# Identity products on TensorE in the norms and the scan's head, and a second output product one step later

### What does this kernel compute?

```python
def _gn(v, G=32, eps=1e-5):
    B_, H_, W_, C_ = v.shape
    g = v.reshape(B_, H_, W_, G, C_ // G)
    m = jnp.mean(g, axis=(1, 2, 4), keepdims=True)
    s = jnp.var(g, axis=(1, 2, 4), keepdims=True)
    return ((g - m) / jnp.sqrt(s + eps)).reshape(v.shape)
...
# layer 1, the scan's own input and what stands behind the scan
delta = jax.nn.softplus(dts + dt_projs_bias[None, :, :, None])
def step(h, inp):
    u_l, d_l, B_l, C_l = inp
    dA = jnp.exp(d_l[..., None] * A)
    dBu = d_l[..., None] * B_l[:, :, None, :] * u_l[..., None]
    h = dA * h + dBu
    y = jnp.sum(h * C_l[:, :, None, :], axis=-1)
    return (h, y)
...
mu = jnp.mean(y, axis=-1, keepdims=True)
var = jnp.mean(jnp.square(y - mu), axis=-1, keepdims=True)
y = (y - mu) * jax.lax.rsqrt(var + 1e-05) * out_norm_w + out_norm_b
y = y * jax.nn.silu(z)
return jnp.einsum('bhwd,cd->bhwc', y, out_proj_w)
...
x = x + _L0_conv_ref(_gn(x), ...)
x = x + _L1_conv_ref(_gn(x), ...)
x = x + _L2_conv_ref(_gn(x), ...)
x = x + _L3_conv_ref(_gn(x), ...)
```

### What was edited?

`keep_busy` multiplies the identity by itself n times into a PSUM bank that nobody reads. It is called in the group norm (3 or 24 times before the first matmul's wait, 9 times behind the second matmul) and, for the scan's first block only, before the waits of `subtract` (10), of the second and third `delta_of` (14 each) and of the first two `turn` (14 each). In `finish_scan` TensorE and VectorE take one step more, and the second half of the output product and its addition are done one step later, for block s - 2, ahead of the variance's matmul and of "scale".

```diff
+def keep_busy(m, bank, n):
+
+    for _ in range(n):
+        m.nc.tensor.matmul(m.ps[:, bank, 0:128], m.ident[:, :], m.ident[:, :], start=True, stop=True)
...
 # group_norm
         def _(pe):
+            keep_busy(m, 2, 3 if have_stats else 24)
             pe.wait_ge(stats_done, 1)
             nc.tensor.matmul(m.ps[0:P, 0, 0:NH], m.group[:, :], dev, start=True, stop=True).then_inc(mean_mm, 1)
             pe.wait_ge(var_in, 1)
             nc.tensor.matmul(m.ps[0:P, 1, 0:NH], m.group[:, :], dev, start=True, stop=True).then_inc(var_mm, 1)
+            keep_busy(m, 2, 9)
...
 # selective_scan, TensorE: subtract(b), delta_of(b, t), turn(b, j)
+                if b == 0:
+                    keep_busy(m, 0, 10)
                 pe.wait_ge(at["mid_out"], b + 1)
...
                 else:
+                    if b == 0:
+                        keep_busy(m, 0, 14)
                     pe.wait_ge(at["sp_act"], 5 * (N2 * b + t))
                     pe.wait_ge(at["sp_dve"], N2 * b + t)
...
+                if b == 0 and j <= 0:
+                    keep_busy(m, 0, 14)
                 if j < 0:
...
 # finish_scan
-        return [bound(s - 1 + i, do) for i, do in enumerate(two)]
+        return [bound(s - len(two) + 1 + i, do) for i, do in enumerate(two)]
...
         def _(pe):
-            for s in range(NT + 1):
-                out, norm = at_step(s, pe, at, out_tensor, norm_tensor)
+            for s in range(NT + 2):
+                last, out, norm = at_step(s, pe, at, out_tensor, out_tensor, norm_tensor)
                 norm("mean")
                 out("z", 0)
                 out("z", 1)
                 out("z", 2)
+                last("out", 1)
                 norm("var")
                 out("out", 0)
-                out("out", 1)
...
         def _(dve):
             ln.constants().then_inc(at["filled"], 1)
-            for s in range(NT + 1):
-                out, norm = at_step(s, dve, at, out_vector, norm_vector)
+            for s in range(NT + 2):
+                last, out, norm = at_step(s, dve, at, out_vector, out_vector, norm_vector)
                 norm("xn")
                 norm("centre")
+                last("add", 1)
+                norm("scale")
                 out("add", 0)
-                norm("scale")
-                out("add", 1)
```

### Where does the old version spend its time?

How to read it: one execution, slowest core, us unless ns; L and a number is a source line. 1 busy time by engine, 2 the same in 40 slices (tenths; PEclk the granted TensorE clock), 3 DMA queues, 4 the chain that set the end, 5 groups by cost and what they waited for, 6 DMA issues and landing times. The chain is left out here.

```text
span 27390.9 us, 304850 instructions
## 1 busy us (share of the span) xinstructions
PE 25258.5 (92%) x87136; PEld 12645.3 (46%) x87136; DVE 23233.1 (85%) x22896; ACT 21214.6 (77%) x39944; POOL 21095.0 (77%) x9545
## 2 busy tenths in 40 slices
PE   7999879999799997999979998899988999889998
PEld 4455434554345543455434554445544455444554
DVE  6799867998679986799867998679986799867998
ACT  4799757997579975799757997579975799757997
POOL 3799736997369973699737997379973799737997
PEclk8999989999899998999989999899998999989999
DMA  0122101221012210122101221012210122101221
GB/s 8 46 63 63 49 6 46 63 63 49 6 46 63 63 49 6 46 63 63 49 6 46 63 63 49 6 47 63 63 50 4 48 63 63 49 4 48 63 63 50
DMA packets 797070, 1246.55 MB, mean 46 GB/s; under 512 B 220832, under 2 KB 238112, under 8 KB 792096
## 3 DMA queue, kind: packets, MB, share of 16 engines
q1 hardware_dynamic: 795360, 1226.47, 15.5%
HBM read 1159.03 MB, written 67.11 MB: 45 GB/s over the span
## 5 line engine op out<-in xcount | busy, mean ns | idle before, releaser
L1603 PE MATMUL ps<-arena,ident 128*128 128x512 f32 x24576 | 11420.9, 596 | 2.8 <-DVE arena L1438 1.8
L1426 DVE TENSOR_TENSOR_SCAN arena<-arena,ps 128x512 f32<-128x512 f32 x7680 | 9266.2, 1265 | 98.5 <-ACT arena L1789 57.6
L1979 POOL TENSOR_TENSOR arena<-arena 128x1536 f32<-128x1536 f32 x1920 | 6634.9, 3461 | 71.3 <-ACT arena L1809 70.3
L1603 PEld LDWEIGHTS ps<-arena,ident 128*128 128x128 f32 x24576 | 4350.6, 190 | 4322.3 <-issue 4019.1
L1800 ACT ACTIVATE scaled<-arena,cols 128x384 f32<-128x384 f32 x10240 | 5807.9, 606 | 673.6 <-PE ps L1572 673.6
L1426 DVE TENSOR_TENSOR_SCAN arena<-ps,arena 128x512 f32<-128x512 f32 x4608 | 5584.5, 1265 | 74.7 <-ACT ps L1789 74.7
L1969 POOL TENSOR_TENSOR arena<-arena 128x1536 f32<-128x1536 f32 x1536 | 5309.6, 3466 | 314.6 <-DVE arena L1426 313.5
L1789 ACT ACTIVATE arena<-arena 128x512 f32<-128x512 f32 x7680 | 5240.7, 713 | 11.6 <-PE ps L1603 11.6
L1572 PEld LDWEIGHTS ps<-ident,scaled 128*128 128x128 f32 x30720 | 3523.6, 141 | 1980.5 <-issue 1110.4
L1572 PE MATMUL ps<-ident,scaled 128*128 128x128 f32 x30720 | 4179.6, 275 | 137.5 <-ACT scaled L1800 60.7
L1789 ACT ACTIVATE ps<-arena 128x512 f32<-128x512 f32 x4608 | 3125.8, 684 | 61.9 <-DVE arena L1426 23.3
(11 more groups left out here) (193 smaller groups left out, 33082.8 us busy)
## 6 DMA issues: line engine op xcount, KB each, us to landing
arena<-rows SPq DMA_DIRECT2D x3456, 256.0 KB, 3.2
spare<-rows SPq DMA_DIRECT2D x640, 256.0 KB, 3.3
arena<-x SPq DMA_DIRECT2D x18, 1536.0 KB, 12.6
x<-arena SPq DMA_DIRECT2D x16, 1536.0 KB, 10.7
arena<-x SPq DMA_DIRECT2D x64, 384.0 KB, 8.7
out<-arena SPq DMA_DIRECT2D x64, 384.0 KB, 3.0
rows<-xd SPq DMA_DIRECT2D x256, 64.0 KB, 2.7
arena<-L_conv_fc_w SPq DMA_DIRECT2D x16, 576.0 KB, 5.2
```

The costliest lines, as they stand in the source:

```text
L1426: nc.vector.tensor_tensor_scan(flip(states(b, n, t)), flip(decays), flip(adds), carry[:, k, N2 * n + t:N2 * n + t + 1], ALU.mult, ALU.add) ...
L1603: nc.tensor.matmul(m.ps[:, t, :], m.ident[:, :], states(b, n, t), start=False, stop=(n == SUMS[t][-1])).then_inc(at[Y_MM[t]], 1)
L1979: nc.gpsimd.tensor_tensor(out, out, each, ALU.mult).then_inc(at["hp_ready"], 1)
```

### How long did it take before?

| what | us |
|---|---|
| median of 3 runs (lowest to highest) | 27385.43 (27367.34 to 27393.52) |
| profiled execution, its own time / its span | 27392.46 / 27390.9 |
| busy: PE, DVE, ACT, POOL | 25258.5 (92%), 23233.1 (85%), 21214.6 (77%), 21095.0 (77%) |
| VectorE's tap line L435: busy, idle before it for the taps' matmuls | 1887.7, 148.0 |
| granted clock (share of full) in image 2, 50 us stretches: first norm and convolution, 3424:3474 | 0.59 |
| scan's head, 4324:4374 and 4374:4424 | 0.73, 0.76 |
| the scan, 4424:6574 | 1.00 |
| behind the scan, 6624:6674 | 1.00 |
| last norm and convolution, 6774:6824 | 0.66 |

### What was predicted before the run?

Outside the untouched, nearly full scan, cross-engine chains set the end of three short stretches per image while TensorE idles. Terms of 98, 28 and 32 us sum to 158 us, 0.6%: 27230 us predicted, between 27130 and 27325.

### What happened to the run time?

The edit saved 0.53% of the run time.

The changed kernel takes 27246.54 us (median of 5 runs, 27231.04 to 27259.21) against 27393.52 us before on the same chip (5 runs, 27367.34 to 27413.46). The ratio is 0.9947, with a 95% interval from 0.9935 to 0.9959: 147 us or 0.5% faster, where 155 us had been forecast. The profiled execution has a span of 27229.4 us, 161.5 us under the one before.

What follows compares the result with a forecast made beforehand.

Steps and rivals of the forecast that it cites:

- 98 us behind the scan: Behind the scan: scaling freed of 2.55 us a step, 0.8 given back; 1.75 us for 7 steps of 8 images.
- 28 us in the scan's head: Scan's head: identity products raise TensorE's clock, each `delta_of` falls from 2.04 us to about 1; 3.5 us an image.
- 32 us in the norms, convolutions and the projection: Convolutions' first ten passes fall from 7.47 us to about 4.3, counting in part; with the projection 4 us an image.
- TensorE would be nearly full behind the scan: Steps behind the scan: with the new order TensorE is nearly full, so no more than 1.75 us a step.
- the estimate from the transposes: Scan's head: an identity product as two transpose-like passes, 0.26 us at the high clock and 0.58 at the low.
- the projection, which TensorE bounds, gains more: Projection: gains more than the convolutions, whose gain counts only in part; together 4 us an image, 32 us.
- The strongest way to slower: Scan's head: clock stays low, five waits delayed 3 to 5 us each, 175 us, time near 27460; slower 0.04.

### Why was the prediction right, and where two of its terms were not?

The forecast was 27230 us, from three terms: 98 us behind the scan, 28 us in the scan's head, 32 us in the norms, convolutions and the projection. The kernel took 27246.54 us, ratio 0.9947 (0.9935 to 0.9959). That the sum held is in part luck: one term was too large and another too small.

**The main cause of the gain** is two things that add up, shown apart. With only the second output half moved a step later, the kernel took 27334.55 us against 27389.94 (0.9978, interval 0.9969 to 0.9988); with only the identity products, 27326.32 us (0.9977, 0.9967 to 0.9986). Their 55 and 64 us make 119 of the 147, and the intervals are wide enough for the rest. By stages, in eight images, the first is 56 us (behind the scan, 116.29 us an image before and 109.30 after) and the second 81 us (head 28 us with the scan behind it, norms and convolutions 53 us).

**Behind the scan: mechanism right, size wrong.** The forecast said that the addition of the first output half holds back the scaling by 2.55 us a step, that the half product put in front of the variance gives 0.8 us of it back, and so 1.75 us a step for 7 steps, 98 us in all. The scaling did move up to the end of its exponential, but the usual step fell only from 14.13 to 13.24 us, and 56 us came out.

The failed step is that in the sum the scaling kept its length and GpSimd's sum for the next block's mean kept off the path. Moved earlier, the scaling runs at the same time as that sum: 1.02 us a tile where it took 0.68, and GpSimd's second addition 1.34 us where it took 1.09. TensorE also waits for the sum now, 0.96 to 0.98 us in each usual step. With the sum cut to one column in the changed kernel, the scaling took 0.69 us, the step 12.03 us, and the stretch from the first to the last scaling 84.66 us an image instead of 91.70; with the same cut in the kernel before, where sum and scaling do not meet, the step stayed at 14.13 us. So the sum at its new time took back 56 us, as much as was left. That the overlap makes the scaling longer is shown; how the 56 us divide between it and TensorE's wait for the sum is not.

The second thing missing was the end: the last step but one puts an old output half in front of the new one, and the last scaling to the statistics takes 17.60 us instead of 15.62, 16 us in all.

On the other side stands a gain that the forecast did not have. In the kernel before one step of each image took 15.83 us, with TensorE at a granted clock of 0.50 for 3.3 us of it. All three profiled runs in the old order show it in all eight images, and none of the five in the new order shows it: 1.7 us an image, 13.5 us in all. With the sum cut short, the stretch to the last scaling is 128 us shorter than in the kernel before (100.67 to 84.66 us an image), more than forecast, since the step is then 2.1 us shorter and not 1.75 and the long step is gone.

**That TensorE would be nearly full behind the scan** was put forward as the bound. It became the bound only in the run with the short sum: its work of 12.04 us a step (14 matmuls of two passes of 0.43 us each) against a step of 12.03. In the changed kernel TensorE idles about 1 us of each step of 13.24, waiting for GpSimd's sum.

**The scan's head: right.** The forecast of 3.5 us an image compares with 3.66 us to the first scan. Fourteen products took 3.39 us in a wait of 3.39, a little under the forecast (3.6): 0.24 us each at the granted clock of 1.00, where the estimate from the transposes was 0.26. `delta_of` fell from 2.04 to 1.09 us, its granted clock from 0.50 to 1.00. That it is the clock is shown by a run with one product in place of each group: granted clock 0.50, `delta_of` at 2.04 us and the head at 35.25 us, as before.

**The norms, convolutions and the projection: sign right, sizes and places wrong.** Forecast were 4 us an image, more of it in the projection than in the convolutions. Measured are 6.6: the first convolution 2.8, the last one 3.6, the first and fourth norm 0.6 together, the third norm and its convolution -0.4, and the projection nothing (51.67 us before and after). The failed step is "the projection, which TensorE bounds, gains more". TensorE stopped 2.9 us before the projection's first matmul and the clock was 0.50 on both sides of that gap. From the changed kernel's stretches (columns: stretch, length, busy of PE, PEld, DVE, ACT, POOL, granted clock, DMA share, GB/s):

```profile
4198.00:4201.00 3.00, 2.23 (x11) 1.93 (x10) 2.17 (x2) 1.98 (x1) 3.00 (x4) 0.50 0.00 0
4201.00:4204.00 3.00, 0.84 (x1) 0.50 (x2) 0.00 (x0) 0.00 (x0) 1.82 (x6) 0.50 0.09 33
4204.00:4207.00 3.00, 3.00 (x5) 1.30 (x4) 0.00 (x0) 0.05 (x1) 0.00 (x0) 0.50 1.03 300
```

In the convolutions the forecast discounted the gain since VectorE is busy with its own first taps. It was busy, but it waited for TensorE again at the second step and later, and all those waits shrank together: 148.0 us before, 97.3 after, a difference of 51 us. Which products do it was not asked in the forecast: the nine behind the second matmul alone give 58.13 us in the first convolution (60.93 before, 58.10 with all), the 24 in front alone 61.44. That the clock decides, and not the products as such, is shown by one run, the changed kernel with GpSimd's sum cut short: its first convolution began at 1.00 in image 1 and took 58.09 us, and at 0.50 in image 2 and took 61.56, with the same nine products in front. The last convolution of image 2 shows the same between the two kernels: in the kernel before it began at 0.50 behind an idle stretch, in the changed one at 1.00 behind the nine products. The first convolution just named, at 0.50 behind the same products, shows that it does not come out so every time.

**The strongest way to slower** was that the clock would stay low and the identity products delay the head's five waits by 3 to 5 us each. The clock did come up. In the run with half the products, in which it stayed at 0.50 for most of the head, seven products took 3.35 us (0.48 us each, not 0.58) and ended with the wait, so nothing was delayed.

**What the profile adds that the change did not do.** The chunked state-space stage is 25 us shorter in the profile of the changed kernel (457.3 us an image against 460.4). With the identity products alone it had a mean of 462.0 us, and in every profiled run it varies between 452 and 470 us by image, at a granted clock between 0.83 and 0.87 over the stage in the kernel before and the changed one. It is spread, and part of why the profiled spans differ by 161.5 us and the medians by 147.

### What carries over to other kernels?

When an instruction is moved earlier on its engine, look at what runs on the other engines at its new time: here VectorE's scaling, landing beside a GpSimd addition, took 1.02 us a tile where it took 0.68, and the addition, now on the path, took back 56 us of what the move could have given. Look also at whether the clock holds in the old order: one step of each image ran for 3.3 us at a granted clock of 0.50 and took 15.83 us instead of 14.14, and the new order removed that too. Before filling TensorE's waits with idle products, find the last wait before the work that TensorE bounds: nine products there gave nearly the whole gain of the convolutions (the first took 58.13 us, before 60.93), and 24 earlier ones nothing for what followed (61.44). Here the gain hung on the clock coming up just in time (58.09 us from a start at 1.00 and 61.56 from one at 0.50, in one run), so read it from the granted clock in several passes over the same code and not from one.

### What did the runs show of the hardware that had not been expected?

- The same instructions in the same kernel find the clock at 1.00 in one image and at 0.50 in the next: with the nine products in front, first convolutions of 58.1 and of 61.5 us stood side by side in one run (two of eight, and four of eight).
- Where scaling and sum overlap, the instructions lose unequally (image 2 of the changed kernel, from 6606.87): GpSimd's first addition, which was running when the scaling began, took 1.26 us as in the kernel before (1.27); the scaling's three tiles took 1.02, 1.58 and 0.68 us, and the second addition 1.42.
- The granted clock stayed at 0.50 under steady work: in the run with half the products in the head, TensorE was busy for 11.80 of 12.00 us (4346 to 4358) at 0.50. What raised it from about 4361 on, no run shows.
- An identity product of 128x128 in f32 took 0.24 us at a granted clock of 1.00 (28 passes in 3.39 us, changed kernel from 4329.82) and 0.48 us at 0.50 (14 passes in 3.35 us, half the products, from 4352.04).
- The nine products behind the third norm made its convolution begin 1.0 us later in every image of the changed kernel (5.70 us from the norm's shift instead of 4.66): VectorE, done with the norm, waited 2.46 us, and TensorE's first matmul came 2.6 us behind its last identity product. Without the nine it was back at 4.68 us. Why TensorE came late there and not behind the fourth norm (0.42 us) was not settled.
